# A graph layer and a max-plus feed-forward layer: constants, loads and stores moved, a loop hint, and the last stage's begin and end reordered

**Profile.** How to read it: one execution, slowest core, us unless ns; L and a number is a source line. 1 busy time by engine, 2 the same in 40 slices (tenths; PEclk the granted TensorE clock), 3 DMA queues, 4 the chain that set the end, 5 groups by cost and what they waited for, 6 DMA issues and landing times. The chain is left out here.

```text
span 14726.2 us, 234843 instructions
## 1 busy us (share of the span) xinstructions
PE 10602.6 (72%) x53340; PEld 3996.6 (27%) x53340; DVE 13932.6 (95%) x12807; ACT 13560.6 (92%) x15112; POOL 11216.3 (76%) x4808
## 2 busy tenths in 40 slices
PE   8995566666666666666666666666666666999998
PEld 5664111111111111111111111111111112454454
DVE  6775899999999999999999999999999998999998
ACT  3444899999999999999999999999999998999998
POOL 2333999999999999999999999999999990000000
PEclk9996899999999999999999999999999999999999
DMA  2116788888888888888888888888788885333332
GB/s 58 46 44 221 255 276 271 272 275 272 274 271 277 271 275 272 271 275 279 275 273 270 275 273 272 275 271 277 270 273 275 273 274 173 79 83 80 84 78 71
DMA packets 1077229, 3287.93 MB, mean 223 GB/s; under 512 B 118296, under 2 KB 344352, under 8 KB 1074086
## 3 DMA queue, kind: packets, MB, share of 16 engines
q1 hardware_dynamic: 987180, 2784.16, 57.3%
q0 software_dynamic: 89216, 493.12, 10.1%
HBM read 3045.97 MB, written 163.79 MB: 218 GB/s over the span
## 5 line engine op out<-in xcount | busy, mean ns | idle before, releaser
L1051 ACT ACTIVATE t_achain<-t_achain 128x976 f32<-128x976 f32 x12240 | 10737.4, 1252 | 168.1 <-PE t_achain L999 167.1
L1084 DVE SCALAR_TENSOR_TENSOR t_vchain<-t_row,cut,t_vchain 128x992 f32<-128x992 f32 x9144 | 10681.8, 1251 | 102.9 <-PE t_vchain L999 56.9
L999 PE MATMUL t_achain<-t_ax,t_awt 64*128 64x464 bf16 (+1 forms) x24576 | 4786.4, 380 | 3580.0 <-ACT t_achain L1051 3137.7
L967 POOL TENSOR_TENSOR t_grun<-t_grun,t_grow 128x1600 f32<-128x1600 f32 x2040 | 7264.4, 3561 | 6.7
L999 PE MATMUL t_vchain<-t_vx,t_vwt 64*128 64x480 bf16 (+1 forms) x18432 | 3626.5, 376 | 98.1 <-DVE t_vchain L1084 63.6
L999 PEld LDWEIGHTS t_achain<-t_ax,t_awt 64*128 64x128 bf16 x24576 | 1183.2, 93 | 7890.2 <-ACT t_achain L1051 7724.3
L970 POOL TENSOR_SCALAR t_grun<-t_grun,wt 128x1600 f32<-128x1600 f32 x2040 | 3233.8, 1585 | 0.1
L1255 POOL DMA_DIRECT2D f_cl<-f_cvx x128 | 109.6, 857 | 2185.4 <-DVE f_cvx L1454 2165.3
L999 PEld LDWEIGHTS t_vchain<-t_vx,t_vwt 64*128 64x128 bf16 x18432 | 910.8, 93 | 1036.6 <-DVE t_vchain L1084 986.6
L1390 ACT ACTIVATE f_piece<-f_t,f_rel,coef 128x1024 f32<-128x1024 f32 x768 | 920.2, 1231 | 0.2 <-DVE f_ccv L1505 0.2
L1287 PE MATMUL f_chain<-f_t,f_diag 128*128 128x512 f32 x1536 | 790.2, 640 | 176.3 <-ACT f_chain L1403 170.2
(11 more groups left out here) (129 smaller groups left out, 6758.4 us busy)
## 6 DMA issues: line engine op xcount, KB each, us to landing
t_row<-dx_scratch SPq DMA_DIRECT2D x4608, 496.0 KB, 5.8
t_grow<-dx_scratch POOLq DMA_DIRECT2D x256, 1600.0 KB, 10.8
f_t<-t_scratch SPq DMA_DIRECT2D x128, 512.0 KB, 3.6
f_cl<-f_cvx POOLq DMA_DIRECT2D x128, 512.0 KB, 4.4
t_scratch<-t_vout SPq DMA_DIRECT2D x74, 496.0 KB, 5.0
t_vx<-dxs_scratch SPq DMA_DIRECT2D x591, 48.0 KB
t_vx<-dxs_scratch SPq DMA_DIRECT2D x591, 45.0 KB
dxs_scratch<-n_part SPq DMA_DIRECT2D x96, 256.0 KB, 3.9
```

What stands on the lines that cost most here:

```text
L967: pool.tensor_tensor(grun[:, f], old, src, ALU.add).then_inc(g_moved, 1)
L999: mm = pe.matmul(chain[:, lo:hi], weights[p0:p0 + HALF], x[p0:p0 + HALF, 0:hi - lo], start=first, stop=True, skip_group_check=True)
L1051: act.activation(achain[g][:, 0:AW], achain[g][:, 0:AW], ACT.Relu).then_inc(a_relued, 1)
L1084: ins = dve.scalar_tensor_tensor(chain, row[:, r], cut, chain, ALU.max, ALU.max)
```

**Starting point.**

| what | value |
|---|---|
| time, median of 3 (lowest to highest) | 14729.18 us (14722.13 to 14733.91) |
| profiled execution: time, span | 14728.3 us, 14726.2 us |
| busy in the span: VectorE, ScalarE, GpSimd, TensorE | 95%, 92%, 76%, 72% |
| ScalarE relu of max-plus (L1051), busy; idle before it | 10737.4 us; 168.1 us |
| VectorE maximum of max-plus (L1084), busy; idle before it | 10681.8 us; 102.9 us |
| TensorE matmuls, chain A and chain V (L999), busy | 4786.4 us, 3626.5 us |
| DMA from 1380 to 1420 us (norm stage): share of 16 engines, rate | 0.94, 322 GB/s |
| granted clock, mean of the span | 0.973 |

**Task.**

```python
def reference(x, adj, ...):
    x = x + _L0_gnn_ref(_layernorm(x, axis=-1), adj, ...)
    x = x + _L0_ffn_ref(_layernorm(x, axis=-1), ...)
    return x

def _L0_ffn_ref(x, Wt, bt, sl_cvx, of_cvx, sl_ccv, of_ccv, alpha, Wc, bc, Wg, bg, Wd, bd):
    ...
    s = jax.nn.sigmoid(alpha)
    def blk_fn(xx):
        t = jnp.max(xx[:, None, :] + Wt[None, :, :], axis=-1) + bt
        z = t[:, :, None]
        cvx = jnp.max(z * sl_cvx[None] + of_cvx[None], axis=-1)
        ccv = jnp.min(z * sl_ccv[None] + of_ccv[None], axis=-1)
        return s * cvx + (1.0 - s) * ccv
    trop = jax.lax.map(blk_fn, xb).reshape(T, FFN)
    classical = jax.nn.gelu(xf @ Wc + bc, approximate=False)
    g = jax.nn.sigmoid(xf @ Wg + bg)
    fused = g * trop + (1.0 - g) * classical
    out = fused @ Wd + bd
```

**Change tried.**

- The constant parts of the max-plus operands (ones, noughts and selection matrices) move into buffers that live through all stages, and are copied in the first stage from the input `sel` by 32 DMAs on ScalarE's queue, each in pieces of 256 bytes (128 bf16), instead of being filled by GpSimd and VectorE and loaded by SyncE on entry to max-plus.
- Norm writes no fp32 dx for the first 11 of its 32 blocks, all rows of it for the next 4, and every second row for the last 17; its SyncE steps are unrolled.
- The first loads of x in max-plus are cut as 8 and 7 units in one DMA for each half and part, and spread over SyncE's and ScalarE's queues.
- The loop on TensorE in max-plus gets hint_back_edge.
- In the last stage the first tile of t is loaded first and starts the chain, the first products and their readings are woven into the first step, and the waits for diag and wc are split. At the end the down products of the last block run plane by plane into ps_h, the last two planes after the last two additions, and the result is stored in four parts.

```diff
--- before.py
+++ after.py
@@ -33,6 +33,8 @@
 ROWS = SEL + PARTS
 BIG = 3.4028234663852886e38
 A_WIDE, V_WIDE = 976, 992
+A_COUNT, V_COUNT = 6, 9
+BANK = 512
 
 
 def steps(eng, n, body):
@@ -95,6 +97,11 @@
 
         self.wt = ctx.enter_context(self.nc.sbuf_tensor("wt", [P, self.FT, self.D + 1], F32))
         self.cut = ctx.enter_context(self.nc.sbuf_tensor("cut", [P, self.FT, self.D // 2], F32))
+
+        self.ax, self.vx = (ctx.enter_context(self.nc.sbuf_tensor(n, [P, self.D // UNIT, BANK], BF16))
+                            for n in ("ax", "vx"))
+        self.awt = ctx.enter_context(self.nc.sbuf_tensor("awt", [P, 2, UNIT, 2, P], BF16))
+        self.vwt = ctx.enter_context(self.nc.sbuf_tensor("vwt", [P, 2, UNIT // 2, 2, P], BF16))
 
 
 def newton_rsqrt(dve, sh, n, var, root, done, at):
@@ -136,6 +143,7 @@
         w_done, turned, part_done, rest_done = sem("p_w"), sem("p_turned"), sem("p_part_s"), sem("p_rest_s")
         sig_done, coef_done, ws_out = sem("p_sig_s"), sem("p_coef_s"), sem("p_ws_out")
         cut_done = sem("p_cut_s")
+        const_in = sem("p_const")
         NLOAD = 14
 
         with nc.Block() as block:
...
@@ -166,6 +173,7 @@
                     sp.dma_start(s.wp_d[m, FT // 2 * NQ:].rearrange("p g f -> p (g f)"),
                                  part[0:UNIT // 2, m, DH, 0:2 * P]).then_inc(ws_out, 16)
                 sp.wait_ge(ws_out, 16 * PARTS * (DH + 3))
+                sp.wait_ge(const_in, 16 * (8 + 8 * 3))
 
             @block.gpsimd
             def _(pool):
@@ -181,6 +189,23 @@
 
             @block.scalar
             def _(act):
+
+
+                one, nought = (io["sel"][0, k:k + 1, :].partition_broadcast(HALF - SEL) for k in range(2))
+                for x, row, last in ((s.vx, one, 0), (s.ax, one, 0), (s.awt, nought, PARTS), (s.vwt, nought, PARTS)):
+                    for p0 in (SEL, HALF + SEL):
+                        flat = x[p0 + last:p0 + HALF - SEL]
+                        flat = flat.rearrange("p a b -> p (a b)") if last == 0 else \
+                            flat.rearrange("p a b g f -> p (a b g f)")
+                        flat = flat.rearrange("p (r f) -> p r f", f=P)
+                        act.dma_start(flat, row[last:].to_broadcast(list(flat.shape))).then_inc(const_in, 16)
+                for n in range(2):
+                    for g in range(2):
+                        for p0 in (0, HALF):
+                            act.dma_start(s.awt[p0:p0 + SEL, n, :, g], io["sel"]).then_inc(const_in, 16)
+                            for k in range(2):
+                                act.dma_start(s.vwt[p0 + k:p0 + SEL:2, n, :, g], io["sel"][k::2, k::2])\
+                                    .then_inc(const_in, 16)
                 act.wait_ge(turned, 1)
                 act.activation(part[:, 0], psw[:], ACT.Identity).then_inc(part_done, 1)
                 act.wait_ge(rest_done, 1)
@@ -606,6 +631,9 @@
     TT = 4
     W = TT * P
     NI = s.T // W
+
+
+    A_BLOCKS, V_BLOCK = A_COUNT * A_WIDE // W, -(-(s.T - V_COUNT * V_WIDE) // W)
     with ExitStack() as ctx:
         def sb(name, shape, dt=F32):
             return ctx.enter_context(nc.sbuf_tensor(name, shape, dt))
@@ -638,11 +666,18 @@
                 def store(i, par):
                     sp.wait_ge(lo_done, i + 1)
                     sp.wait_ge(xT_done, i + 1)
-                    sp.dma_start(s.xT_d.rearrange("(c p) t -> p c t", p=P)[:, :, ds(i * W, W)], xT[:, par])\
-                        .then_inc(out[par], 16)
-                    sp.wait_ge(dxT_done, i + 1)
-                    sp.dma_start(s.dx_d.rearrange("(c p) t -> p c t", p=P)[:, :, ds(i * W, W)], dxT[:, par])\
-                        .then_inc(out[par], 16)
+                    xT_to = s.xT_d.rearrange("(c p) t -> p c t", p=P)[:, :, i * W:(i + 1) * W]
+                    dx_to = s.dx_d.rearrange("(c p) t -> p c t", p=P)[:, :, i * W:(i + 1) * W]
+                    if i < A_BLOCKS:
+                        for c in range(DH):
+                            sp.dma_start(xT_to[:, c], xT[:, par, c]).then_inc(out[par], 16)
+                    else:
+                        sp.dma_start(xT_to, xT[:, par]).then_inc(out[par], 16)
+                        sp.wait_ge(dxT_done, i + 1)
+                        if i < V_BLOCK:
+                            sp.dma_start(dx_to, dxT[:, par]).then_inc(out[par], 16)
+                        else:
+                            sp.dma_start(dx_to[1::2], dxT[1::2, par]).then_inc(out[par], 16)
                     for m in range(PARTS):
                         sp.dma_start(s.dxs_d[m].rearrange("(c p) t -> p c t", p=P)[:, :, ds(i * W, W)],
                                      part[:, par, m]).then_inc(out[par], 16)
@@ -657,7 +692,8 @@
 
                 load(0, 0)
                 load(1, 1)
-                steps(sp, NI - 2, step)
+                for i in range(NI - 2):
+                    step(i, i // 2, i % 2)
                 store(NI - 2, 0)
                 store(NI - 1, 1)
                 for par in range(2):
...
@@ -823,6 +854,17 @@
 
         def halves(width):
             return (0, 0, BANK), (HALF, BANK, width)
+
+        def load_first(eng, x, units, begin, width, arrived):
+
+            u0, u1 = units
+            k = part_of(u0)
+            eng.sem_inc(arrived[k], (GROUP[k] - PARTS) * X_IN)
+            for p0, lo, hi in halves(width):
+                for m in range(PARTS):
+                    of = s.dxs_d[m, u0 * UNIT:u1 * UNIT, begin + lo:begin + hi]
+                    eng.dma_start(x[p0 + m * UNIT:p0 + (m + 1) * UNIT, u0:u1, 0:hi - lo],
+                                 of.rearrange("(u j) t -> j u t", j=UNIT)).then_inc(arrived[k], 16)
 
         with nc.Block() as block:
             @block.sync
@@ -899,17 +941,9 @@
                     if kk == 2 and au == 0:
                         store_a(c * 2 + (R - 1) // 4, (R - 1) % 4, c * (SPANS * A_SPAN) + R * PASSES)
 
-                sp.wait_ge(pad_done, 4)
-                sp.wait_ge(wt_pad, 4)
-                for n in range(2):
-                    for g in range(2):
-                        for p0 in (0, HALF):
-                            sp.dma_start(awt[p0:p0 + SEL, n, :, g], io["sel"]).then_inc(const_in, 16)
                 load_vwt(0)
                 load_awt(0)
-                for u in range(NU - 1):
-                    load_vx(0, u)
-                    load_ax(0, u)
+                load_first(sp, vx, (0, 8), v_begin(0), VW, vx_in)
                 sp.wait_ge(room_clear, 4)
                 with sp.Fori(0, NC) as c:
                     for i in range(SPANS):
@@ -931,13 +965,6 @@
 
             @block.gpsimd
             def _(pool):
-                for x in (vx, ax):
-                    for p0 in (PAD, HALF + PAD):
-                        pool.memset(x[p0:p0 + PAD], 1.0).then_inc(pad_done, 1)
-                pool.wait_ge(pad_done, 4)
-                for x in (*aout, *vout):
-                    pool.memset(x[:], 0.0).then_inc(room_clear, 1)
-
                 NL = 2 * D // GR
 
                 def load_rows(n):
@@ -947,6 +974,8 @@
 
                 load_rows(0)
                 load_rows(1)
+                for x in (*aout, *vout):
+                    pool.memset(x[:], 0.0).then_inc(room_clear, 1)
                 for half in range(2):
                     moves, maxes = half * GF * D, half * GF * (D - 1)
                     for d in range(D):
@@ -983,10 +1012,6 @@
 
             @block.tensor
             def _(pe):
-                pe.wait_ge(const_in, 8 * 16)
-                pe.wait_ge(pick_done, 8)
-                pe.wait_ge(pad_done, 4)
-
                 def span(i):
                     na, nv = pe.snap(i * A_SPAN), pe.snap(i * V_SPAN)
 
@@ -1031,11 +1056,15 @@
                         a_pass(4 * t + 3)
                         v_pass(3 * t + 2)
 
-                with pe.Fori(0, NC * SPANS) as i:
+
+                with nc.Fori(0, NC * SPANS, engines=(mybir.EngineType.PE,), hint_back_edge=True) as i:
                     span(i)
 
             @block.scalar
             def _(act):
+                load_first(act, ax, (0, 8), 0, AW, ax_in)
+                load_first(act, vx, (8, NU - 1), v_begin(0), VW, vx_in)
+                load_first(act, ax, (8, NU - 1), 0, AW, ax_in)
                 act.sem_inc(a_relued, 2)
 
                 def unit(r, u):
@@ -1057,15 +1086,6 @@
 
             @block.vector
             def _(dve):
-                for w in (awt, vwt):
-                    for p0 in (PAD, HALF + PAD):
-                        dve.memset(w[p0:p0 + PAD], 0.0).then_inc(wt_pad, 1)
-                dve.wait_ge(const_in, 8 * 16)
-                for n in range(2):
-                    for g in range(2):
-                        for p0 in (0, HALF):
-                            dve.tensor_tensor(vwt[p0:p0 + SEL, n, :, g], awt[p0:p0 + SEL, n, 0:UNIT:2, g],
-                                              awt[p0:p0 + SEL, n, 1:UNIT:2, g], ALU.add).then_inc(pick_done, 1)
```

(112 more changed lines are left out.)

**Outcome.** The kernel needs nearly the same time, 0.47% less.

The changed kernel takes 14652.66 us (median, 14650.42 to 14662.72) against 14729.18 us: ratio 0.9953, 95% interval 0.9942 to 0.9964. It is faster by 0.47%, 76.5 us, less than half of what was forecast, and outside the range.

A forecast was written before the change was run, and what follows sets the result against it. Outside the stage seams and loop back edges, max-plus was taken as paced by ScalarE and VectorE, unchanged. First stage +20, norm -25, max-plus entry -75, loop -50, last stage -8 and -30 sum to -168: 14562 us, range 14520 to 14625.

The forecast's parts named there:

- Six terms: Stage seams and loop back edges: +20 - 25 - 75 - 50 - 8 - 30 = -168 us, giving 14562 us.
- the term of the first stage: First stage: about 15,800 pieces at 2.2 ns, about 35 us of issue before ScalarE's first real instruction; 20 us added.
- the strongest way to slower: First stage: pieces at a fifth of the rate, some 150 us longer, other gains failing; 14786 us; slower given 0.01.
- two other failures: Max-plus: the hint does nothing, and the entry's loads choke one another to a gain of 30 us.
- The loop hint: TensorE's max-plus loop: eleven back edges cost 56.3 us, the hint should hide most; minus 50 us.
- The entry to max-plus: Max-plus entry: without fills and with fewer first loads, the first row lands near 1455 instead of 1530.96; minus 75 us.
- Norm: Norm stage: steps wait for stores to drain; 10 MB of 74 MB dropped is 31 us, counted as minus 25.
- its begin: Last stage, begin: VectorE starts some 20 us earlier, products pushed between its links give back over half; minus 8 us.
- its end: Last stage, end: only an eighth of the down products left after the last addition is issued; minus 30 us.

**Why the prediction was wrong.**

Six terms, one for each place where the change acts, were added up to -168 us. Measured was -76.5 us in the median time and -77.6 in the span. The kernel is faster because max-plus is shorter by 121.6 us (74.7 at its entry, 46.9 behind it), the last stage by 30.6 and norm by 15.7; it is so much less faster than forecast because the first stage grew by 91.3 us. The sign was right, the size was not, and the term of the first stage makes up most of the error.

**The first stage: the step that failed, and the main cause of the small gain.** The change fills the constant parts of four operands by DMAs on ScalarE's queue, in 15,808 pieces of 256 bytes with the copies of the selection matrices, and the forecast was +20 us for it. The prediction took 2.2 ns a piece from the selection copies of the old kernel, whose pieces come from 768 different rows, and laid it on all pieces, of which 6592 (the fills) come from two rows only. Those came at one in 14.0 ns (2146 packets from 10 to 40 us), held ScalarE's queue until 69 us and its first conversion until 109.75, and made the stage 132.5 us long instead of 41.2: +91.3 us, not +20. With the same pieces read from distinct rows, the same queue, order and destinations, the stage took 72.0 us and the kernel 14587.6. With 2496 of the 6592 pieces from one row it took 90.1 us, with one row for each partition (16 in all) 70.1, with 64 rows that all partitions share 71.0. So a single row as the source of every piece of a fill costs 60 us of the 91. The other 31 are the price of some 16,000 small pieces ahead of ScalarE's work. Here too 2.2 ns was too good: with distinct rows the fills took 3.3 ns a piece and the copies 2.8 while SyncE's loads were moving, and 2.0 once these were over. How much of the 31 us is SyncE's share no run shows.

This possibility stood in the prediction as the strongest way to slower: pieces from the same rows at a fifth of the rate, 150 us. The rate was well guessed (a fifth of the rate is 11 ns a piece; measured were 14.0 as the pieces moved, 10.4 of queue time), but it was laid on all 15,800 pieces where only the 6592 of the fills had it, so the 150 us were too long; the chance was too small, and the case was tied to two other failures that did not come. The range held no room for it as a case of its own.

**The loop hint: right.** In the old kernel TensorE stood still for 56.3 us in all at the eleven returns of its max-plus loop, and the forecast was that the hint takes 50 of them away. The waits are gone; the stretch from VectorE's first maximum to the stage's end is 46.9 us shorter though a late row costs 7.9 us at its start (1.2 us at the same place in the old kernel), and with the changed kernel's hint alone taken out it took 14703 us, 49 more by the ratios, and the same stretch 53.8 us more in the traces. The Trainium skill, page "Runtime: NRT & Kernel Launch", section "Instruction fetch mechanics", says that a taken branch out of the window of fetched instructions makes the engine wait for a fetch of the target. The trace agrees with such a stall: in the old kernel TensorE's waits are put down to "issue", that is to nothing that the profile shows, once for each of the eleven returns, 5.1 us on average, and with the hint there are none. The fetch itself is in no row.

**The entry to max-plus: right.** -74.7 us measured until VectorE's first maximum for -75 forecast, as the fills and constants are gone from there and 6 loads of x instead of 60 stand ahead of the first row of dx on SyncE's queue. What each of the two gave no run shows; the row is still what VectorE waits for.

**Norm: direction right, size off.** The forecast was that a step waits for its stores, so that fewer bytes of dx shorten it about in proportion, by 25 us in all. Steps took 7.15 us before. Without dx they took 6.3, with half of it 6.7, and with all of it 7.1. Had bytes alone set the pace, taking away 22% and 11% would have given 5.6 and 6.4. The DMA share fell from 0.96 to 0.89 and 0.91. The waits of the stage, before (1188 to 1432 us) and after (1279 to 1506 us), in us, times, longest:

```profile
DVE n_xn L732 <- DMA n_x<-x_scratch: 67.0, 29, 4.6
...
ACT n_xT L710 <- DMA dxs_scratch<-n_part: 36.6, 30, 3.1
```

```profile
DVE n_xn L768 <- DMA n_x<-x_scratch: 49.4, 28, 2.8
...
ACT n_xT L746 <- DMA dxs_scratch<-n_part: 18.8, 25, 1.6
```

ScalarE's wait for the stores fell by 17.8 us and VectorE's for the next x by 17.6, close to the gain of 15.7 us; both are still there. What holds a step at 6.3 us was not tried. This part rests on the two traces alone.

**The last stage.** The forecast was 8 us less at its begin, where VectorE starts earlier but gives more than half back, and 30 less at its end, where only an eighth of the down products should be left after the last addition is issued. The second step starts 40.4 us after the stage does, not 48.4: -8 as forecast, and the VectorE piece that came 22 us earlier did give most of it back in a wait of 10.89 us, as expected. The end, from the issue of the last addition, fell from 43.95 to 19.3 us, -24.6 for -30: TensorE began the down products after its last link, at 14614.2, and worked through until 14645.4 without a gap, so 75 of their 128 matmul records, and not an eighth, came after that issue. The limit there is TensorE's own work, not the addition that it used to wait for. These parts too rest on the two traces alone.

Added up, the misses are +71.3 (first stage), +9.3 (norm) and +5.4 (end). What the other terms and the graph layer miss adds up to +4.

**What to carry to other kernels.**

Before a rate per piece is carried from one DMA to another, compare the addresses read, not only size and count: a constant that is spread from one 256-byte row of DRAM through thousands of pieces cost 60 us here, and 16 copies of the row, or a memset by idle engines, took it away. Work moved "to where there is room" has to be priced in the stage that receives it, where the transfers stood ahead of the first instruction of the engine that issued them. A loop of thousands of instructions on an engine that others wait for should have its back edges looked up in the waits; eleven of 5 us were worth 0.3% of this kernel.

**What the hardware showed.**

- Pieces that are all read from one 256-byte row of DRAM moved one in 14.0 ns (about 18 GB/s, 10 to 40 us) in the fills of 16 partitions, one in 14.3 ns while SyncE's queue moved 72 packets in 17 us (40 to 57 us), and one in 13.5 ns in the fills of 13 partitions (1004 packets from 20 to 33.6 us, in the kernel in which these alone kept their single row). From distinct rows the same pieces took 3.3 ns. Nearly the same rate in all three fits reads that follow each other; where they are held is not shown.
- The profile shows this as idle DMA engines: ScalarE's queue had 9.0% of the 16 engines' time in packets from 10 to 40 us while it was blocked, and 97.4% in the same stretch when the rows were distinct. A low DMA share does not say that a queue moves freely; the count of packets in the window does.
- The slow fills hold up what is moved beside them. SyncE's load of bt, 1024 elements of 4 bytes, was there for VectorE at 7.22 us before, at 33.97 with the fills from one row, and at 14.57 with distinct rows.
